# A graph attention kernel on one core: the opening statistics in smaller batches, shared out differently over the engines

**Profiler page.** One profiled execution on the slowest core, in us unless ns is written; L12 is line 12 of the kernel. 1 busy time (PEld: TensorE's weight loads), 2 busy tenths in 40 slices (PEclk: granted clock), 3 DMA queues, 4 the chain that ended last, 5 costly groups with the idle time before them and its releaser, 6 DMA issues.

```text
span 390.8 us, 8519 instructions
## 1 busy us (share of the span) xinstructions
PE 378.0 (97%) x3299; PEld 300.3 (77%) x3299; DVE 228.8 (59%) x744; ACT 199.5 (51%) x434; POOL 73.2 (19%) x137
## 2 busy tenths in 40 slices
PE   3998999999999999999999999999999999999996
PEld 2987899989989988988988988986545554554596
DVE  5989999888768768768768768764210310110112
ACT  4999987576596586686686686642200000000010
POOL 3951220151240140101221130010432000000000
PEclk9999999999999999999999999999999999999999
DMA  7699999729999399105688674000199991000000
GB/s 242 59 106 140 108 108 108 81 72 146 107 107 107 30 88 107 20 0 52 56 80 73 62 70 37 0 0 0 14 107 106 124 125 40 27 27 2 27 29 29
DMA packets 15327, 27.57 MB, mean 71 GB/s; under 512 B 1992, under 2 KB 2888, under 8 KB 15176
## 3 DMA queue, kind: packets, MB, share of 16 engines
q0 software_dynamic: 11520, 20.98, 55.3%
q1 hardware_dynamic: 3496, 6.24, 4.8%
q10 hardware_dynamic: 288, 0.07, 0.1%
HBM read 88.08 MB, written 2.11 MB: 231 GB/s over the span
## 4 chain that ended last, share of the span: by engine, by line
PE 91%; DVE 7%; DMA 1%; ACT 1%; issue 0%; SPq 0%; DVEq 0%
PE aux L969 28%; PE acc L884 28%; PE aux L887 19%; PE acc L892 5%; PE acc L890 4%; DVE XAB L584 2%; PE acc L952 2%; PE aux L925 2%; DMA x<-x_dram 1%; DVE M L515 1%; PE aux L919 1%; DVE neg L625 1%; DVE st L499 1%; PE acc L825 1%; DVE pos L618 1%
## 5 line engine op out<-in xcount | busy, mean ns | idle before, releaser
L884 PE MATMUL acc<-XAB,pos 128*128 128x258 f16 x1008 | 225.1, 273 | 2.2 <-DVE neg L625 2.2
L887 PE MATMUL aux<-XAB,neg 128*128 128x258 f16 x672 | 151.0, 272 | 0.0
L382 ACT ACTIVATE key<-s_row,bsj 128x512 fp8e4<-128x512 f32 x192 | 123.6, 710 | 32.9 <-DVE neg L625 32.8
L884 PEld LDWEIGHTS acc<-XAB,pos 128*128 128x128 fp8e4 x1008 | 98.4, 98 | 11.9 <-DVE neg L625 2.7
L969 PE MATMUL aux<-M,h 128*128 128x512 fp8e4 x384 | 84.2, 379 | 0.0
L892 PE MATMUL acc<-XAB,neg 128*128 128x129 f16 x336 | 74.9, 223 | 0.0
L890 PE MATMUL acc<-XAB,neg 128*128 128x129 f16 x336 | 73.7, 219 | 0.0
L887 PEld LDWEIGHTS aux<-XAB,neg 128*128 128x128 fp8e4 x672 | 65.4, 97 | 8.0
L969 PEld LDWEIGHTS aux<-M,h 128*128 128x128 f16 x384 | 37.5, 98 | 43.5
L618 DVE TENSOR_TENSOR pos<-M,key 128x512 uint32<-128x512 uint32 x64 | 44.2, 691 | 38.3 <-PE acc L892 27.9
L791 DVE TENSOR_TENSOR tt<-acc,b 128x128 f32<-128x128 f32 x32 | 7.3, 284 | 90.6 <-PE acc L952 90.6
(11 more groups left out here) (103 smaller groups left out, 307.2 us busy)
## 6 DMA issues: line engine op xcount, KB each, us to landing
M<-adj_dram POOLq DMA_DIRECT2D x64, 256.0 KB, 12.0
XAB<-adj_dram POOLq DMA_DIRECT2D x16, 256.0 KB, 18.9
x<-x_dram SPq DMA_DIRECT2D x8, 256.0 KB, 4.5
out_dram<-x SPq DMA_DIRECT2D x7, 256.0 KB, 2.3
s_row<-s_dram SPq DMA_DIRECT2D x1, 1280.0 KB, 7.1
s_row<-s_dram SPq DMA_DIRECT2D x1, 512.0 KB, 8.7
out_dram<-x SPq DMA_DIRECT2D x1, 128.0 KB, 1.7
out_dram<-x SPq DMA_DIRECT2D x2, 64.0 KB, 1.8
```

The source lines that it names most:

```text
L382: last = a(key[:, o + k * IG:o + (k + 1) * IG].bitcast(F8), s_row[:, g * IG:(g + 1) * IG], ACT.Relu, bias=bsj[:, j:j + 1], scale=BIG, satu ...
L884: mm(acc[b][:, 0:2 * W], dp, XA[:, j, :, :].rearrange("p k w -> p (k w)"), start=first, stop=end, skip_group_check=True)
L887: last = mm(aux[b][:, 0:2 * W], dn, XB[:, j, :, :].rearrange("p k w -> p (k w)"), start=first, stop=end, skip_group_check=True)
```

**Starting point.**

- median of 3 runs: 392.6 us (392.32 to 392.63)
- the profiled execution's own time: 392.65 us
- its span in the profile: 390.8 us
- TensorE busy: 378.0 us, 97%
- VectorE, ScalarE, GpSimd busy: 228.8, 199.5, 73.2 us
- busy in the first 20 us: VectorE, ScalarE, GpSimd: 15.13, 14.23, 13.37 us

**Task.**

```python
def layernorm(x):            # over the last axis, eps 1e-5
    return (x - mean(x)) / sqrt(var(x) + 1e-5)

def layer0(x, adj, W, a):    # x 4096x128, adj 4096x4096 of 0 and 1, about 0.4% ones
    h = x @ W.T
    e = leaky_relu((h @ a[:128])[:, None] + (h @ a[128:])[None, :], 0.2)
    return softmax(where(adj > 0, e, -9e15), axis=1) @ h

def layer1(adj, x, W, b):
    return relu(((adj * adj) @ x) @ W + b)

x = x + layer0(relu(layernorm(x)), adj, W0, a)
x = x + layer1(adj, relu(layernorm(x)), W1, b1)
```

**Modification.** The statistics of x are handed to GpSimd in five batches of 4, 4, 8, 8 and 8 tiles, not four of 8. The x chunks 1 and 3 are issued on ScalarE's DMA queue, between and after its two small loads. GpSimd, not VectorE, spreads the two attention vectors over `uT`. ScalarE, not VectorE, copies the third turned group out of PSUM. ScalarE centres group by group, with its copies put at other places between them. VectorE takes the statistics of the fourth batch before it copies the second turned group and makes the first scores.

```diff
--- before.py
+++ after.py
@@ -61,11 +61,13 @@
 ROUNDS = [(g, 0, NB) for g in ORDER[:-1]] + [(ORDER[-1], 0, 2), (ORDER[-1], 2, 1), (ORDER[-1], 3, 1)]
 SC = 4096.0
 EPS = 1e-5
+BY_ACT = (1, 3)
 W = F + 1
-XQ = 4
-QB = NJ // XQ
-XH = 2 * XQ
+QB = 8
+XH = 8
 HB = NJ // XH
+BATCHES = ((0, 1), (1, 2), (2, 4), (4, 6), (6, 8))
+XQ = len(BATCHES)
 NT = 3
 KACT = 3
 SUMS = (2, 13, 15, 17, 19, 20, 21, 22, 22)
@@ -228,14 +230,18 @@
 
             return XAB[:, :].bitcast(U8)[:, m * NJ * IG:(m + 1) * NJ * IG]
 
+        def load_x(eng, h):
+            w = HB * F
+            eng.dma_start(x[:, h * w:(h + 1) * w], x_in[:, h * w:(h + 1) * w]).then_inc(x_here[h], 16)
+
         block = ctx.enter_context(nc.Block())
 
 
         @block.sync
         def _(sp):
             for h in range(XH):
-                w = HB * F
-                sp.dma_start(x[:, h * w:(h + 1) * w], x_in[:, h * w:(h + 1) * w]).then_inc(x_here[h], 16)
+                if h not in BY_ACT:
+                    load_x(sp, h)
 
             sp.dma_start(w0t[:, :], w0t_in).then_inc(w_here, 16)
             sp.dma_start(w1[:, :], w1_in).then_inc(w_here, 16)
@@ -270,12 +276,13 @@
                             base=0, pattern=[[-1, P]], channel_multiplier=1).then_inc(ident_made, 1)
 
             def x_deviations(q):
-                r = slice(q * QB, (q + 1) * QB)
+                lo, hi = BATCHES[q]
+                r = slice(lo * HB, hi * HB)
                 pool.wait_ge(x_stats, q + 1)
                 p.tensor_scalar(nm[:, r], mv3[:, r, 0], -1.0, 0.0, ALU.mult, ALU.add).then_inc(nm_made, 1)
                 p.tensor_scalar(ve[:, r], mv3[:, r, 1], EPS, 1.0, ALU.add, ALU.mult).then_inc(ve_made, 1)
                 pool.wait_ge(ve_made, q + 1)
-                p.tensor_tensor(rs[:, r], ve[:, r], half[:, :], ALU.pow).then_inc(x_devs, 1)
+                p.tensor_tensor(rs[:, r], ve[:, r], half[:, 0:(hi - lo) * HB], ALU.pow).then_inc(x_devs, 1)
 
             def load(g, c, n, to):
                 if n:
@@ -317,12 +324,16 @@
                 e_step(p.tensor_scalar(d, d, 1.0, 0.0, ALU.mult, ALU.min))
 
             early = NT * NB
+            pool.wait_ge(a_here, 16)
+            for k in range(2):
+                p.tensor_copy(uT[:, k * F:(k + 1) * F], a2[:, k:k + 1].to_broadcast([P, F])).then_inc(a_spread, 1)
             x_deviations(0)
             x_deviations(1)
+            x_deviations(2)
             load_adj(0, (0,))
-            x_deviations(2)
+            x_deviations(3)
             load_adj(0, (1,))
-            x_deviations(3)
+            x_deviations(4)
             pool.wait_ge(x_devs, XQ)
             p.tensor_scalar(rsc[:, :], rs[:, :], SC, 0.0, ALU.mult, ALU.add).then_inc(rsc_made, 1)
             load_adj(0, range(2, NCH))
@@ -355,23 +366,39 @@
         def _(act):
             a = nc.scalar.activation
             act.dma_start(a2[:, :], a_in).then_inc(a_here, 16)
+            load_x(act, 1)
             act.dma_start(w0[:, :], w0_in).then_inc(w0_here, 16)
+            load_x(act, 3)
             early = NT * NB
 
-            for q in range(XQ):
-                act.wait_ge(nm_made, q + 1)
-                for j in range(q * QB, (q + 1) * QB):
-                    ins = a(hc[:, j * F:(j + 1) * F], x[:, j * F:(j + 1) * F], ACT.Relu, bias=nm[:, j:j + 1])
-                    if j % NB == NB - 1:
-                        ins.then_inc(hc_made, 1)
-                if q == 0:
-                    act.wait_ge(wa_summed, 1)
-                    a(wa[:, :], aux[3][:, 0:2 * F + 2], ACT.Copy).then_inc(wa_made, 1)
-                    act.wait_ge(ht_turned, 1)
-                    a(hT[:, 0:IG], acc[0][:, :], ACT.Copy).then_inc(ht_by_act, 1)
-                if q == 2:
-                    act.wait_ge(si_turned, 1)
-                    a(s_turned[0:NB, :], aux[0][0:NB, 0:P], ACT.Copy).then_inc(s_turned_made, 1)
+            def centred_x(h):
+                for j in range(h * HB, (h + 1) * HB):
+                    last = a(hc[:, j * F:(j + 1) * F], x[:, j * F:(j + 1) * F], ACT.Relu, bias=nm[:, j:j + 1])
+                last.then_inc(hc_made, 1)
+
+            def turned_x(g):
+                act.wait_ge(ht_turned, g + 1)
+                a(hT[:, g * IG:(g + 1) * IG], acc[g][:, :], ACT.Copy).then_inc(ht_by_act, 1)
+
+            act.wait_ge(nm_made, 1)
+            centred_x(0)
+            act.wait_ge(nm_made, 2)
+            centred_x(1)
+            act.wait_ge(wa_summed, 1)
+            a(wa[:, :], aux[3][:, 0:2 * F + 2], ACT.Copy).then_inc(wa_made, 1)
+            turned_x(0)
+            act.wait_ge(nm_made, 3)
+            centred_x(2)
+            centred_x(3)
+            act.wait_ge(nm_made, 4)
+            centred_x(4)
+            act.wait_ge(si_turned, 1)
+            a(s_turned[:, :], aux[0][0:NB, 0:P], ACT.Copy).then_inc(s_turned_made, 1)
+            turned_x(2)
+            centred_x(5)
+            act.wait_ge(nm_made, 5)
+            centred_x(6)
+            centred_x(7)
 
             def keys(g, c, first=0, end=KACT):
                 t, o = g * NCH + c, (c % 2) * CH
@@ -493,12 +520,12 @@
                 dve.wait_ge(dve_steps, n[0])
 
             def statistics(q):
-                for h in (2 * q, 2 * q + 1):
+                for h in range(*BATCHES[q]):
                     dve.wait_ge(x_here[h], 16)
                     for j in range(h * HB, (h + 1) * HB):
                         last = dv.bn_stats(st[:, j * 6:(j + 1) * 6], x[:, j * F:(j + 1) * F])
                     last.then_inc(stats_made, 1)
-                for h in (2 * q, 2 * q + 1):
+                for h in range(*BATCHES[q]):
                     dve.wait_ge(stats_made, h + 1)
                     for j in range(h * HB, (h + 1) * HB):
                         last = dv.bn_aggr(mv[:, 2 * j:2 * j + 2], st[:, j * 6:(j + 1) * 6])
@@ -533,20 +560,17 @@
                                         rs[:, r].unsqueeze(2).to_broadcast([P, NB, 2]), ALU.mult)
 
             statistics(0)
-
-            dve.wait_ge(a_here, 16)
-            for k in range(2):
-                dv.tensor_copy(uT[:, k * F:(k + 1) * F], a2[:, k:k + 1].to_broadcast([P, F])).then_inc(a_spread, 1)
             statistics(1)
             statistics(2)
+            statistics(3)
             turned_x(1)
             dve.wait_ge(cols_summed, 1)
             dve.wait_ge(x_devs, 1)
             dve.wait_ge(consts, 5)
             scores_of(0).then_inc(si_made, 1)
-            statistics(3)
-            turned_x(2)
+            statistics(4)
             dve.wait_ge(cols_summed, 2)
+            dve.wait_ge(x_devs, 2)
             scores_of(1).then_inc(cols_read, 1)
             dve.wait_ge(cols_read, 1)
             dv.tensor_scalar(bsj[:, 0:2 * NB], sj[:, 0:2 * NB], BIG, None, ALU.mult).then_inc(sj_early, 1)
@@ -851,7 +875,7 @@
             cols(1)
             pe.wait_ge(s_turned_made, 1)
             first_row()
-            pe.wait_ge(ht_by_dve, 2)
+            pe.wait_ge(ht_by_act, 2)
             pe.wait_ge(cols_read, 1)
             cols(2)
             sum_hn(0, SUMS[0])
```

**Outcome.** Run time stayed within half a per cent, up by 0.17%.

The changed kernel took 393.19 us (median of 20 runs, 392.8 to 393.69), the kernel before 392.63 us (20 runs beside it, 391.7 to 393.28). The ratio is 1.0017, 95% interval 1.0010 to 1.0024: slower by about 0.6 us.

A forecast was written before the change was run, and what follows sets the result against it. No single engine was to set the pace through the first 23 us; GpSimd's five batches and ScalarE's load would end the keys at 22.3 us, moving the first exponentials and the end by about +0.45 us: 393.0 us, range 391.7 to 393.8.

The forecast's parts named there:

- The sum: GpSimd's batch starts before the exponentials: first four-tile batch near 4.95 us, 2.35 us per batch, fourth at 12.7, fifth about 15.6.
- from about 22 us on a shift of the first exponentials shifts the end one for one: From about 22 us VectorE and ScalarE chain without gaps, then TensorE is full; the end shifts about one for one.
- a batch of four tiles is hardly cheaper for GpSimd: GpSimd's statistics batches: 2.35 us each, mostly the power, which takes 1.63 us at the median with 4 columns too.
- The strongest way to the other side: GpSimd's 4-column power costs 1.0 us, ScalarE's slack is used up, time falls to 392.0 us; no separate chance given.
- ScalarE's extra copy of the third turned group pushes the last tiles back: ScalarE before the exponentials: the copy adds 0.58 us; the last eight tiles begin near 16.1 us, where they began at 15.04.
- VectorE's gain is lost in waiting for centred tiles: VectorE before the exponentials: some 1.5 us lighter by two spreads, one wait and one copy, but lost waiting for ScalarE's tiles.
- the first exponentials move by about +0.45 us: ScalarE's keys end at 22.3 us, with 0.65 us spare before exponentials at 21.82, so these start about 0.45 us later.
- The fourth and fifth batches, put at 12.7 and 15.6 us: GpSimd's last two batches: fourth at 12.7 us, with 0.7 us for an adjacency issue, fifth at about 15.6 us.

**Why the prediction was right, and where its steps were not.**

The main cause of the measured outcome is the late landing of the fourth chunk of x (chunk 3, tiles 12 to 15). Issued on ScalarE's queue at 2.13 us, it landed at 9.1 us, where it had landed at 6.5 us, and VectorE stood 1.60 us waiting for it. With all chunks on SyncE's queue and the rest of the change in place, the kernel took 391.71 us; with the two queues it took 393.19 us. The rest of the change wins some 0.8 us against the kernel before (391.71 against 392.48 us beside it, ratio 0.9978, 0.9969 to 0.9987), and the two queues cost 1.3 to 1.5 us on top of it: 1.48 us between the two medians, 1.33 us when each is taken against the kernel before that ran beside it. Together that is the measured +0.6 us. On the kernel before, the two queues alone cost 0.8 us (393.28 against 392.48 us).

The forecast was 393.0 us and slower by a little, and 393.19 us was measured. The number was near by luck, through two errors that offset each other: GpSimd's small batches were priced too high, and the landing of x was left out. The sum had GpSimd's third batch, the first of eight tiles, at 4.95 + 2 x 2.35 = 9.65 us. It began at 8.98 us with x on one queue and at 10.63 us in the changed kernel.

- **That from about 22 us on a shift of the first exponentials shifts the end one for one: right.** Over eight kernels, the one before, the changed one and six with parts of the change put back or made alone, the profiled execution's time less the start of the first exponential stayed at 370.7 to 370.8 us, while that start went from 21.27 to 23.36 us.
- **That a batch of four tiles is hardly cheaper for GpSimd, as its power takes 1.63 us with four columns too: wrong, and this is the first step that failed.** The two small powers took 1.05 and 1.01 us, the wide ones 1.64 to 1.81 us. A small batch cost 1.68 us, not 2.35, so the two together were 1.3 us cheaper than the sum had them. The estimate took the median of eight powers in a later stage; what came was near their shortest, 1.01 us. But the saving bought no earlier batch: with x on one queue the three batches of eight began at 8.98, 11.99 and 14.88 us, and those with the same tiles before the change at 8.93, 11.93 and 14.81 us. GpSimd sat idle for 0.47 us before the first of them, until VectorE's statistics were there. The same form takes 1.63 us at the median in that later stage of the changed kernel too; what lengthens it there wasn't tried.
- **What the prediction left out: when x lands.** It said nothing on the split over two queues. This is the term whose absence hid the main cause. The split set GpSimd's third batch back from 8.98 to 10.63 us, by 1.65 us, and the first exponential from 21.29 to 22.87 us, by 1.58 us. These 1.6 us stood in for GpSimd's 1.3 us, which weren't there, and for the cost of the copy below, which didn't show.
- **The strongest way to the other side, that the power costs 1.0 us and the time is 392.0 us: its condition came true, its time didn't.** With that power and x on one queue the kernel took 391.71 us, and ScalarE's slack of 0.65 us before the exponentials was gone, as this rival had it. So it was near for the computing part; the transfer took the gain back.
- **That ScalarE's extra copy of the third turned group pushes the last tiles back: no cost shown.** The copy is on the chain that ended last in the changed kernel (0.48 us), but a second path is as long. With the copy given back to VectorE, the time was 393.23 us with two queues and 391.96 us with one, against 393.19 and 391.71 us with the copy on ScalarE. Freed of it, ScalarE waited 0.30 us for GpSimd's last batch with two queues, and 0.26 us for VectorE before the first exponential with one.
- **"VectorE's gain is lost in waiting for centred tiles": too strong.** In the changed kernel VectorE waited 0.23 us for centred tiles, and 1.60 us for chunk 3. With x on one queue the gain was cut, but not lost: VectorE had the arguments of the exponentials ready at 21.1 us, where it had them at 21.8 us before, but ScalarE was busy with its keys until the first exponential at 21.29 us, with no wait before it. So ScalarE takes over as the last and caps the gain at 0.53 us in these traces. The trace points to VectorE's lighter load as the source of the gain; the parts of the change that make it up were not tried one by one.
- **That the first exponentials move by about +0.45 us: they moved by +1.05 us in the profiled execution,** which was itself 0.44 us above its kernel's median. The fourth and fifth batches, put at 12.7 and 15.6 us, began at 13.64 and 16.52 us.

Why does chunk 3 land so late? Its issue was not late: 2.13 us, and 2.1 us before. The DMA engines were full from 4 to 8 us in both kernels. Windows of 2 us of the kernel before (us, engines busy, clock, share of the DMA engines, GB/s):

```profile
4.00:6.00 2.00, 0.00 (x0) 0.00 (x0) 1.56 (x10) 0.00 (x0) 0.00 (x0) 1.00 1.02 370
6.00:8.00 2.00, 1.22 (x6) 1.22 (x6) 2.00 (x17) 1.17 (x4) 1.26 (x3) 1.00 1.04 393
```

The same windows of the changed kernel:

```profile
4.00:6.00 2.00, 0.00 (x0) 0.00 (x0) 1.77 (x11) 0.23 (x1) 0.90 (x4) 1.00 0.98 271
6.00:8.00 2.00, 0.56 (x2) 0.59 (x3) 1.49 (x10) 1.60 (x6) 1.67 (x5) 1.00 1.01 364
```

A second queue brought no more bytes per second over these four microseconds, but fewer (271 against 370 GB/s from 4 to 6 us). The two other kernels with chunks 1 and 3 on ScalarE's queue show the same, 267 and 268 GB/s; with chunks 6 and 7 there it was 375 GB/s, so a second queue doesn't always bring that dip, and its cause is open. The split did change the order: SyncE, which no longer issued chunks 1 and 3, issued chunk 4 at 1.6 us, ahead of chunk 3, and chunk 5 at 2.1 us, together with it. The instructions that issue x on ScalarE's queue, from 2.1 to 2.3 us, in the changed kernel (duration ns, start; then the time to landing):

```profile
L235 ACTq DMA_DIRECT2D x<-x_dram x1: 454/454/454, 2.1 to 2.1; - x1
...
DMA to landing us min/median/max: 7.0/7.0/7.0
```

Chunks 4 and 5, issued at 1.6 and 2.1 us, took 5.5 and 6.3 us and were there at 7.1 and 8.4 us, ahead of chunk 3, which so became the sixth to land. The Trainium skill, page DMA: Bandwidth & Descriptors, section Issuing engines are not separate DMA queues, says that copies started by different engines run on the same 16 DMA engines and interleave; the traces agree, by those rates and landings. Its section Queues, rings and completion order says that each DMA engine takes turns between the queues it has work for, one packet at a time. By that rule two chunks needed late slow the early ones too when they are on the second queue. The trace agrees: with chunks 6 and 7 there, chunk 6 landed at 5.8 us, ahead of chunk 2, and chunk 3 landed at 8.0 us, against 7.0 us with one queue, and that kernel took 392.48 us. The converse was tried as well: with one queue, and chunk 3 issued seventh, it landed at 9.6 us and the kernel took 393.3 us. Most of the delay is the order. In the four kernels with one queue the sixth chunk landed 1.4 to 1.9 us after the fourth; with the rest of the change in place and the chunks in order, the fourth landed at 7.0 us and the sixth at 8.9 us, and chunk 3, sixth in the changed kernel, landed at 9.1 us. What is left, 0.2 us against that kernel and 1.2 us against the kernel before (sixth chunk at 7.9 us), is about the spread of the one-queue kernels among themselves, whose sixth chunk landed from 7.9 to 9.0 us.

**What to carry to other kernels.**

When loads are spread over queues, work out in which order the pieces will land and compare it with the order in which they are used: here the DMA engines were already full, a second queue moved no more bytes and reshuffled the chunks, and the late fourth piece of eight cost 1.3 to 1.5 us of a kernel that is otherwise faster by 0.8 us. Undo the transfers and the computing of a mixed change separately, as one can hide the other. For a small instruction whose time varies, carry its whole range through the sum, not its median from another stage.

**What was not expected of the hardware.**

- GpSimd's power on 128x4 floats took 1.05 and 1.01 us at 6 to 9 us of the run and 1.63 us at the median of eight later ones of the same form (1.01 to 1.79 us in the changed kernel); on 128x8 it took 1.64 to 1.81 us. The cause of the spread is open.
- Eight chunks of 256 KB on one queue moved at 370 and 393 GB/s over the windows 4 to 6 and 6 to 8 us of the kernel before; over two queues, with chunks 1 and 3 on the second, at 271 and 364 GB/s. Two more kernels with that split had 267 and 268 GB/s in the first window; the split with chunks 6 and 7 on the second queue had 375 GB/s. The last chunk landed at 9.2 us with one queue and at 9.9 us with two, as SyncE's last one took 6.8 us from its issue at 3.1 us. The later end can't be put down to the queues: with one queue the last one landed at 10.2 us in the kernel with the rest of the change.
